# Decoder layer with RWKV, cross-attention and a quantised FFN: key blocks by DMA, FFN integers copied as words, exponents formed elsewhere, and a new order of work

### What does this kernel compute?

```python
# 1. RWKV time mixing: k, v, r are projections of x mixed with x of the token before
p  = max(pp, u + k);  y = (e^(pp-p) * aa + e^(u+k-p) * v) / (e^(pp-p) * bb + e^(u+k-p))
p2 = max(pp + w, k);  aa = e^(pp+w-p2) * aa + e^(k-p2) * v;  bb = e^(pp+w-p2) * bb + e^(k-p2)
x1 = layernorm(x + (sigmoid(r) * y) @ Wo.T)
# 2. cross-attention, 16 heads of 16 channels, RMS norm and rope on q and k
x2 = layernorm(x1 + softmax(q @ k.T / 4) @ v @ Wo.T)
# 3. FFN (inner 1024): activations as integers of -128..127, weights as -1, 0, 1
x3 = layernorm(x2 + bitlinear(silu(bitlinear(x2, w_gate)) * bitlinear(x2, w_up), w_down))
```

### Which lines change?

- A copy of the transposed keys goes to `k_t`, and eight DMAs per batch place the heads' rows in `k_blk` (zeroed once); the eight masked ScalarE copies go.
- ScalarE copies the FFN's hidden integers as 32-bit words, f16 with their offset of 1536; `wd_q` becomes f16, and one more product per half batch (`neg_half` with `wd_part`) takes the offset off.
- `z` goes. VectorE forms `d_new` and `d_cur` from PSUM, GpSimd forms `d_old` and limits `d_cur`, and ScalarE adds the decay as a bias, in two instructions.
- The values change sign (`ev`, `cur_v` and the residual), and `gate_scale` and `up_scale` come from one instruction.
- The products of attention weights and values alternate between the two halves and with the FFN's down products; gate and up products are split in two pieces. All engines have a new order.

The core of the diff; for the new bodies of GpSimd and TensorE only added lines are shown:

```diff
@@ -355,6 +359,14 @@
                                  v_sb[p][r:r + k, :].rearrange("s (g h d) -> s g h d", g=G, d=DH)[:, :, h, :]
                                  ).then_inc(v_placed[p], 16)
+            def place_keys(b, p, m):
+                wait(sp, kts_ready, b + 1)
+                wait(sp, st_ready, 5 * b - 5)
+                for h in range(HG):
+                    sp.dma_start(k_blk[p][h * DH:(h + 1) * DH, :, h * S:(h + 1) * S],
+                                 k_t[p][h * DH:(h + 1) * DH, :, :]).then_inc(k_placed[p], 16)
             def store(b, p, m):
                 wait(sp, x_ready[2], b + 1)
                 sp.dma_start(out_v[b], outb[p][:, :, :]).then_inc(stored[p], 16)
...
@@ -557,6 +566,17 @@
                 pool.tensor_tensor(out=dx[:, :, :], in0=x_t[p][:, :, 1:1 + T], in1=x_t[p][:, :, 0:T], op=ALU.subtract
                                    ).then_inc(dx_ready, 1)
+            def rwkv_decay(b):
+                pool.wait_ge(pp_ready, b + 1)
+                wait(pool, e_ready[1], b)
+                pool.tensor_tensor(out=d_old[:, :, :], in0=pp[:, :, 0:T], in1=pp[:, :, 1:1 + T], op=ALU.subtract
+                                   ).then_inc(d_ready[1], 1)
+            def rwkv_limit(b):
+                pool.wait_ge(cur_exp_ready, b + 1)
+                wait(pool, e_ready[2], b)
+                pool.tensor_scalar(d_lim[:, :, :], d_cur[:, :, :], E_MAX, NEG_INF, ALU.min, ALU.max).then_inc(d_ready[2], 1)
             def rwkv_den(b):
                 pool.wait_ge(state_ready, b + 1)
                 pool.wait_ge(e_ready[2], b + 1)
...
@@ -582,21 +602,23 @@
...
+                if s[3]: k_scale(s[3][0])
+                if s[6]: ln_scale(2, s[6][0])
+                if s[2]: rwkv_newton(s[2][0])
+                if s[1]: rwkv_limit(s[1][0])
+                if s[1]: rwkv_decay(s[1][0])
+                if s[2]: q_newton(s[2][0])
+            schedule(pool, body, 6, warm)
...
@@ -660,14 +682,10 @@
                 wait(act, v_placed[p], 16 * len(V_PIECES) * m)
                 sc.activation(v_sb[p][:, :], pk[0:S, C:2 * C], ACT.Copy).then_inc(kcopy_ready, 1)
-            def keys_blocked(b, p):
+            def keys_copied(b, p, m):
                 act.wait_ge(kt_ready, b + 1)
-                wait(act, st_ready, 5 * b - 5)
-                for h in range(HG):
-                    last = sc.activation(k_blk[p][:, :, h * S:(h + 1) * S],
-                                         pr[:, 0:G * S].rearrange("p (g s) -> p g s", g=G), ACT.Copy,
-                                         scale=head_mask[:, h:h + 1])
-                last.then_inc(kblk_ready, 1)
+                wait(act, k_placed[p], 16 * HG * m)
+                sc.activation(flat(k_t[p][:, :, :]), pr[:, 0:G * S], ACT.Copy).then_inc(kts_ready, 1)
             def gate(b, u):
                 act.wait_ge(gate_ready, 4 * b + u + 1)
...
@@ -676,10 +694,15 @@
             def weight(b, n):
-                dst, src, scale = ((e_new, d_new, 1.0), (e_old, d_old, -1.0), (e_cur, d_cur, 1.0), (e_r, rneg, 1.0))[n]
+                dst, src = ((e_new, d_new), (e_old, d_old), (e_cur, d_lim), (e_r, rneg))[n]
                 act.wait_ge(d_ready[n], b + 1)
                 wait(act, rw_ready, b)
-                sc.activation(dst[:, :, :], src[:, :, :], ACT.Exp, scale=scale).then_inc(e_ready[n], 1)
+                if n == 1:
+                    for g in range(G):
+                        last = sc.activation(dst[:, g, :], src[:, g, :], ACT.Exp, bias=wneg[:, g:g + 1])
+                    last.then_inc(e_ready[n], 1)
+                else:
+                    sc.activation(dst[:, :, :], src[:, :, :], ACT.Exp).then_inc(e_ready[n], 1)
             def reciprocal(b):
...
@@ -713,8 +736,7 @@
                 act.wait_ge(hqt_ready, 2 * b + j + 1)
                 if j == 0:
                     wait(act, down_ready, 2 * b)
-                sc.activation(flat(hq_t[:, j, :, :]), (pt, pu)[j][:, :].bitcast(f16), ACT.Identity,
-                              bias=magic_n[:, 0:1]).then_inc(hqts_ready, 1)
+                sc.activation(flat(hq_t[:, j, :, :]).bitcast(f32), (pt, pu)[j][:, :], ACT.Copy).then_inc(hqts_ready, 1)
             def ln_apply(i, b, dst):
...
@@ -935,17 +958,17 @@
                     last = mm(dst, neg_ind[:, g, n * P:(n + 1) * P], m_t[:, :], start=False, stop=True)
                 last.then_inc(st_ready, 1)
-            def attend(b, p, m, j, q):
-                if q == 0:
+            def attend(b, p, m, j, q, s):
+                if q == 0 and s == 0:
                     pe.wait_ge(pt_ready, 5 * b + 5)
                     pe.wait_ge(v_placed[p], 16 * len(V_PIECES) * m + 16 * len(V_PIECES))
-                for s, (g, n) in enumerate(PAIRS[q]):
-                    k, c0 = ROWS[n], (g * HG + HEAD0[n]) * VW
-                    last = mm(pb[j][:, c0:c0 + NHEAD[n] * VW], p_t[0:k, q, s, j * P:(j + 1) * P],
-                              v_blk[p][0:k, g, n, 0:NHEAD[n] * VW], start=q == 0 and s == 0,
-                              stop=q == 4 and s == 1, skip_group_check=True)
-                if q == 4:
+                g, n = PAIRS[q][s]
+                k, c0 = ROWS[n], (g * HG + HEAD0[n]) * VW
+                last = mm(pb[j][:, c0:c0 + NHEAD[n] * VW], p_t[0:k, q, s, j * P:(j + 1) * P],
+                          v_blk[p][0:k, g, n, 0:NHEAD[n] * VW], start=q == 0 and s == 0,
+                          stop=q == 4 and s == 1, skip_group_check=True)
+                if q == 4 and s == 1:
                     last.then_inc(o_ready, 1)
             def attention_transpose(b):
...
@@ -998,15 +1023,16 @@
-            def down(b, j):
-                pe.wait_ge(hqts_ready, 2 * b + j + 1)
-                if j:
-                    pe.wait_ge(raw_ready[2], 2 * b + 1)
-                else:
-                    pe.wait_ge(h_ready, 4 * b + 4)
-                for n in range(INNER // P):
-                    last = mm(pg[:, 0:C], hq_t[:, j, n, :], wd_q[:, n, :], start=n == 0, stop=n == INNER // P - 1)
-                last.then_inc(down_ready, 1)
+            def down(b, j, part):
+                if part == 0:
+                    pe.wait_ge(hqts_ready, 2 * b + j + 1)
+                    if j:
+                        pe.wait_ge(raw_ready[2], 2 * b + 1)
+                    else:
+                        pe.wait_ge(h_ready, 4 * b + 4)
+                mm(pg[:, 0:C], hq_t[:, j, part, :], wd_q[:, part, :], start=part == 0, stop=False)
+                if part == INNER // P - 1:
+                    mm(pg[:, 0:C], neg_half[:, :], wd_part[:, :], start=False, stop=True).then_inc(down_ready, 1)
...
@@ -1014,60 +1040,92 @@
...
+                if s[4]: gate_product(s[4][0], 0, 0)
+                if s[4]: gate_product(s[4][0], 0, 1)
+                if s[3]: score(s[3][0], s[3][1], s[3][2], 5)
+                if s[4]: up_product(s[4][0], 0, 0)
+                if s[3]: score(s[3][0], s[3][1], s[3][2], 6)
+                if s[4]: up_product(s[4][0], 0, 1)
+                if s[4]: gate_product(s[4][0], 1, 0)
+                if s[4]: gate_product(s[4][0], 1, 1)
+                if s[3]: score(s[3][0], s[3][1], s[3][2], 7)
+                if s[4]: up_product(s[4][0], 1, 0)
+                if s[4]: up_product(s[4][0], 1, 1)
+                if s[4]: gate_product(s[4][0], 2, 0)
+                if s[4]: gate_product(s[4][0], 2, 1)
+                if s[4]: up_product(s[4][0], 2, 0)
+                if s[4]: up_product(s[4][0], 2, 1)
+                if s[4]: gate_product(s[4][0], 3, 0)
+                if s[4]: gate_product(s[4][0], 3, 1)
+                if s[4]: up_product(s[4][0], 3, 0)
+                if s[4]: up_product(s[4][0], 3, 1)
+                if s[2]: q_transpose(s[2][0])
+                if s[4]: hidden_transpose(s[4][0], 0)
+                if s[3]: attend(s[3][0], s[3][1], s[3][2], 1, 0, 0)
+                if s[3]: attend(s[3][0], s[3][1], s[3][2], 0, 0, 0)
+                if s[3]: attend(s[3][0], s[3][1], s[3][2], 1, 0, 1)
+                if s[3]: attend(s[3][0], s[3][1], s[3][2], 0, 0, 1)
+                if s[3]: attend(s[3][0], s[3][1], s[3][2], 1, 1, 0)
+                if s[3]: attend(s[3][0], s[3][1], s[3][2], 0, 1, 0)
+                if s[4]: down(s[4][0], 0, 0)
+                if s[3]: attend(s[3][0], s[3][1], s[3][2], 1, 1, 1)
+                if s[4]: down(s[4][0], 0, 1)
+                if s[3]: attend(s[3][0], s[3][1], s[3][2], 0, 1, 1)
+                if s[4]: down(s[4][0], 0, 2)
+                if s[3]: attend(s[3][0], s[3][1], s[3][2], 0, 2, 0)
+                if s[3]: attend(s[3][0], s[3][1], s[3][2], 1, 2, 0)
+                if s[3]: attend(s[3][0], s[3][1], s[3][2], 0, 2, 1)
+                if s[4]: down(s[4][0], 0, 3)
+                if s[3]: attend(s[3][0], s[3][1], s[3][2], 0, 3, 0)
+                if s[4]: down(s[4][0], 0, 4)
+                if s[3]: attend(s[3][0], s[3][1], s[3][2], 1, 2, 1)
+                if s[3]: attend(s[3][0], s[3][1], s[3][2], 1, 3, 0)
```

(166 more changed lines are left out.)

134 lines of the change are left out of this document (31 added, 103 removed).

### What did one profiled run look like?

The page is one execution under the profiler, slowest core; times in us unless marked ns, Lnnn a source line. Parts: engine busy times, 40 slices in busy tenths (PEclk is TensorE's granted clock), DMA queues, the critical chain, the costliest instruction groups (busy, mean ns, idle before and its releaser), DMA issues. The chain is left out here.

```text
span 1147.4 us, 21276 instructions
## 1 busy us (share of the span) xinstructions
PE 1010.2 (88%) x6434; PEld 749.6 (65%) x6466; DVE 961.8 (84%) x2345; ACT 890.4 (78%) x1654; POOL 632.7 (55%) x1145
## 2 busy tenths in 40 slices
PE   2548899999999999999999999999999999998774
PEld 2336676777776676677776676677776676676551
DVE  2785899998999999999999999998899999895543
ACT  4265788888888888888888888888888888886755
POOL 4364655555566655655565665555566665654300
PEclk7788999999999999999999999999999999998986
DMA  6001101111011111111001111111001111100000
GB/s 228 19 4 24 25 25 33 33 35 34 8 30 34 34 33 33 33 34 34 15 23 35 34 33 33 34 34 35 17 21 34 35 33 33 33 17 12 13 10 18
DMA packets 83109, 36.90 MB, mean 32 GB/s; under 512 B 54837, under 2 KB 82485, under 8 KB 82997
## 3 DMA queue, kind: packets, MB, share of 16 engines
q1 hardware_dynamic: 82997, 35.56, 11.6%
HBM read 24.62 MB, written 8.39 MB: 29 GB/s over the span
## 5 line engine op out<-in xcount | busy, mean ns | idle before, releaser
L500 POOL TENSOR_TENSOR veps<-mv,ln_eps 128x2 f32<-128x2 f32 x96 | 18.9, 197 | 266.1 <-DVE mv L1115 266.1
L945 PEld LDWEIGHTS pb<-v_blk,p_t 128*128 128x128 f32 (+1 forms) x1280 | 149.4, 193 | 9.7 <-ACT p_t L704 9.7
L945 PE MATMUL pb<-v_blk,p_t 128*128 128x51 f32 (+2 forms) x1280 | 152.7, 276 | 2.1 <-ACT p_t L704 2.1
L675 ACT ACTIVATE gate_silu<-pg,gate_scale 128x512 f32<-128x512 f32 x128 | 88.0, 687 | 57.4 <-PE pg L989 55.9
L704 ACT ACTIVATE p_t<-pb 128x512 f32<-128x512 f32 x160 | 90.8, 589 | 43.8 <-PE pb L925 25.4
L1300 DVE TENSOR_REDUCE m_pad<-pb 128x4 bf16<-128x308 f32 x256 | 114.3, 469 | 10.4 <-PE pb L900 10.3
L1237 DVE TENSOR_TENSOR hid<-gate_silu,pu 128x512 f32<-128x512 f32 x128 | 87.7, 685 | 24.6 <-PE pu L989 20.5
L615 ACT ACT_TABLE_LOAD x74 | 94.9, 1283 | 1.3
L1123 DVE SCALAR_TENSOR_TENSOR mix<-dx,vec,x_t 128x256 f32<-128x256 f32 x192 | 86.1, 508 | 5.7 <-POOL dx L557 5.7
L564 POOL TENSOR_TENSOR den_cur<-e_cur,bb 128x512 f32<-128x512 f32 x32 | 37.8, 1182 | 94.1 <-DVE bb L1179 94.0
L850 PE MATMUL pk<-mix,w_sb 128*128 128x256 f32 x256 | 71.8, 407 | 17.0 <-DVE mix L1123 8.8
(11 more groups left out here) (180 smaller groups left out, 2923.6 us busy)
## 6 DMA issues: line engine op xcount, KB each, us to landing
x_t<-xt SPq DMA_DIRECT2D x32, 256.0 KB, 2.8
x_tok<-x SPq DMA_DIRECT2D x32, 256.0 KB, 3.1
out<-outb SPq DMA_DIRECT2D x32, 256.0 KB, 3.4
ctx_t<-ctxt SPq DMA_DIRECT2D x32, 77.0 KB, 3.2
w_sb<-wts SPq DMA_DIRECT2D x8, 256.0 KB, 6.6
v_blk<-v_sb SPq DMA_DIRECT2D x128, 9.6 KB
hid<-wg SPq DMA_DIRECT2D x1, 1024.0 KB, 7.5
hid_int<-wu SPq DMA_DIRECT2D x1, 1024.0 KB, 9.7
```

What stands on the lines that cost most here:

```text
L675: sc.activation(gate_silu[:, u % 2, :], pg[:, :], ACT.Silu, scale=gate_scale[:, u // 2:u // 2 + 1]).then_inc(sil_ready, 1)
L945: last = mm(pb[j][:, c0:c0 + NHEAD[n] * VW], p_t[0:k, q, s, j * P:(j + 1) * P], v_blk[p][0:k, g, n, 0:NHEAD[n] * VW], start=q == 0 and s == 0,
```

### How long did it take before?

| what | value |
|---|---|
| time, median of 3 runs | 1149.51 us |
| span of the profiled execution | 1147.4 us |
| one batch in the steady part (the second reciprocal of `rden`, 559.94 us, to that of the next batch, 592.15 us) | 32.21 us |
| busy over the span: TensorE (PE) | 1010.2 us, 88% |
| VectorE (DVE) | 961.8 us, 84% |
| ScalarE (ACT) | 890.4 us, 78% |
| GpSimd (POOL) | 632.7 us, 55% |
| TensorE, idle in the steady 100 us after 500 us, waiting for VectorE's score maxima | 2.5 us |
| one GpSimd subtraction of 128x512 (`dx`) | 1.04 us |
| one VectorE pass of 128x512 with a PSUM operand (`raw`) | 0.69 us |
| DMA engines, mean busy share | about 0.12 |

### What happened to the run time?

Change in run time: +3.6%.

The changed kernel takes 1189.76 us (median of 4 runs, 1188.84 to 1193.2) against 1149.68 us before: a ratio of 1.0358, with a 95% interval of 1.0341 to 1.0374. It is slower by 40 us, where 29 us faster had been forecast. In the steady part one batch takes 33.70 us (GpSimd's `dx` starts at 431.41 us for one batch and at 465.11 us for the next) in place of 32.21 us; 1.49 us over 27 steady batches make some 40 us.

What follows compares the result with a forecast made beforehand. TensorE, busy 95.01 us of 100, was taken to bound the steady part; 0.9 us less waiting per batch over 32 batches gives 29 us, so 1149.5 - 29 = about 1121 us, between 1092 and 1152 us.

Steps and rivals of the forecast that it cites:

- GpSimd gains two passes, with its 59% busy share affordable: GpSimd, per batch: two added passes of about 1.05 us each, taken as affordable at its 59% busy share.
- ScalarE and VectorE then have slack, and TensorE's waits should shrink from 1.6 us to about 0.7 us: Per batch: ScalarE sheds some 4 us of 27, VectorE 1.2 of 29.4; TensorE waits 0.9 us less, 29 us over 32 batches.
- hardly changes: TensorE's products: two more per batch add about 0.25 us, alternating value and down products may hide about as much; no gain.
- The keys' DMA has some 8 us of products between the transpose and the first score: Key DMAs ahead of the scores: some 8 us of products lie between the keys' transpose and the first score.
- The way in which the time was to end on the other side: GpSimd's passes ahead of layer norms' scales, or key DMAs: TensorE waits 0.8 us more per batch, about 1175 us; slower 0.18.

### Why was the prediction wrong?

**The main cause.** The new order puts seven VectorE instructions with two SBUF operands (four mixes, the product for the denominator, two scans; 3.45 us) back to back beside GpSimd's Newton step for the keys. GpSimd's first instruction there, a 77x16 product of 0.21 us when nothing runs beside it, lasts 3.09 us in the steady part, and ends within 0.02 us of the last of the seven. Everything behind it on GpSimd comes late, and TensorE waits for the scaled keys (0.8 us per batch) and the RWKV output (1.2 us where its clock is full). A batch takes 33.70 us in place of 32.21 us. With the mixes and that product copied from one operand, in the same places and for nearly the same time, the changed kernel took 1114.09 us in place of 1189.76 us and a batch 31.17 us; the same edit in the old order left the kernel before at 1150.2 us. So the holding costs some 2.5 us per batch, more than the whole loss of 1.49 us: about 2.1 us on GpSimd, and up to 0.46 us on VectorE's output product, which was held by GpSimd in every steady batch but one before that edit and in eight of 27 after it.

The Trainium skill's page "SBUF — State Buffer", section "Who interferes with whom", says that a VectorE instruction with two SBUF inputs contends with a GpSimd instruction that reads SBUF; its section "Summary: rules for kernel authors" adds that the second one to issue is fully blocked until the first finishes. The traces agree on who is held: the 77x16 product took 0.21 us beside one-operand VectorE instructions and 3.09 us beside two-operand ones, and GpSimd's product just before it takes 0.72 us beside a VectorE product with one operand in PSUM and with nothing beside it. Where two start within 0.02 us of each other, the second was held, whichever engine it was on. They differ in the length: the 77x16 product was not let in at any of the five or six ends of a VectorE instruction, but only after the last.

**"GpSimd gains two passes, with its 59% busy share affordable": the step that failed.** The prediction gave the new order of work no term, and GpSimd's part it put at nothing because of that share. The two passes were sized rightly (0.61 and 1.36 us, where twice 1.05 us had been put down), but the share said that GpSimd had time, not when, and took the length of its instructions as fixed. From the keys' Newton step to the end of the last added pass it works for 11.7 us without a pause (442.86 to 454.56 us in one batch), with the scaled keys and the RWKV output among what it hands on, and how long that stretch gets depends on what VectorE runs beside it. The added passes themselves, 0.61 and 1.36 us, stand behind the chain's end; with them left out the kernel took 1174.97 us, 0.48 us less per batch, and VectorE's output product, which takes 1.15 us beside the first of them, was back at 0.69 us. That is about a third of the loss.

**"ScalarE and VectorE then have slack, and TensorE's waits should shrink from 1.6 us to about 0.7 us": wrong, and it was the term that the sum was built on.** The waits grew to some 2.9 us per batch (8.7 us in 100 us, three batches). The relief itself was smaller than put down. ScalarE's busy time per batch fell from 26.9 to 24.2 us, by 2.7 us and not 4 us: its word copies take 0.6 us in place of 1.18 us, and one copy of 0.3 us stands for eight, but these eight overlapped, and 29 of them kept ScalarE busy for 8.6 us, 0.30 us each and not 0.42 us. VectorE's busy time, which was to fall by 1.2 us, went from 29.4 to 29.5 us: 0.46 us of that is the held output product, and eight of the passes put down at 0.35 us had kept it busy for 2.4 us, 0.30 us each. In the old order, with the keys spread by masked copies as before, the other parts of the change left a batch at 32.19 us, so that they bring nothing in that order. Only in the new order with one-operand copies did the forecast come about: TensorE's waits were 0.8 us per batch (2.6 us in 100 us), and a batch took 1.0 us less than before the change, where 0.9 us had been forecast.

**TensorE's own work "hardly changes": right.** Value and down products cost 0.10 us each when they alternate and 0.12 and 0.13 us apart, which pays for the two added products: at full clock TensorE is busy for 30.5 us per batch before and 30.6 us after.

**"The keys' DMA has some 8 us of products between the transpose and the first score": right for the new order alone.** In the changed kernel the eight DMAs take 5.1 us to issue and the last 1.8 us to land, and 3.5 us remain before the first score. In the old order, which leaves less time, TensorE waited some 2.5 us per batch for them: all parts of the change together took 1266.72 us, and 1166.28 us with masked copies in place of the DMAs.

**The way in which the time was to end on the other side**, about 1175 us, was that GpSimd's added passes stand ahead of the layer norms' scales in its fixed order, or that the key DMAs delay the scores. It had the engine right and the reason wrong: not the added passes cost most, but a small product that the change had left as it was, and that was held because another engine's order had changed.

### What carries over to other kernels?

Where GpSimd and VectorE work side by side, treat a VectorE instruction with two SBUF operands as taking GpSimd's time too, and look for rows of such instructions beside a GpSimd chain that someone waits for. Exchanging four pieces of VectorE's order here only moved the stall to other GpSimd instructions (1182.07 us in place of 1189.76 us), while one operand less removed it. Before work is moved to an engine with a low busy share, follow that engine's chain in the timeline to the wait that ends it. A small instruction with a mean far above its shape's is the sign: here 77x16 in 3.09 us. And where two such instructions start together, see which is first: the second pays, here 0.46 us of every batch.

### What did the runs show of the hardware that was not expected?

- A GpSimd product of 77x16 was held across the ends of five or six VectorE instructions in a row (3.09 us in place of 0.21 us), but one of 128x32 beside two mixes got in behind the first and took 0.48 us in place of 0.24 us, and one of 128x2 ended with the first of two scans. What decides at the ends is open; it wasn't tried.
- Eight small DMAs of 9.6 KB issued on one queue cost 0.64 us each to issue, 5.1 us in all, against 1.8 us from the last issue to its landing: most of the time until the last block is there goes into issuing.
- The granted clock fell to its lower level for a while in some batches, behind the wait for the scaled keys, and cost little there. Windows view of the changed kernel, behind that wait in one batch and in another, with the clock in the third column from the end:

```profile
584.20:586.40 2.20, 2.20 (x15) 1.99 (x14) 1.84 (x4) 1.60 (x4) 2.20 (x3) 0.50 0.07 14
481.30:485.00 3.70, 3.10 (x23) 2.60 (x24) 2.14 (x5) 2.36 (x5) 3.62 (x8) 1.00 0.04 8
```

TensorE had stood idle for 0.8 us ahead of both. At 0.50, which is 1.2 GHz, four input products took 1.63 us, and at 1.00 they took 1.07 us; but the next wait absorbed most of it: eleven steady batches with the lower clock took 33.69 to 34.05 us, and the others but the first 33.68 to 33.89 us. Stretches of 100 us with a mean clock of 0.95 and of 1.00 pass nearly the same number of products (607 and 609). Why only some batches lose the clock is open.
